# Slot products of the first pair behind the output products of the second, and TensorE's fillers moved

**Trace summary.** The page is one execution under the profiler, slowest core; times in us unless marked ns, Lnnn a source line. Parts: engine busy times, 40 slices in busy tenths (PEclk is TensorE's granted clock), DMA queues, the critical chain, the costliest instruction groups (busy, mean ns, idle before and its releaser), DMA issues. The chain is left out here.

```text
span 432.3 us, 10539 instructions; the slowest of 8 cores (426.0 to 432.3 us)
## 1 busy us (share of the span) xinstructions
PE 356.2 (82%) x4047; PEld 257.9 (60%) x4047; DVE 325.2 (75%) x757; ACT 225.5 (52%) x485; POOL 181.1 (42%) x198
## 2 busy tenths in 40 slices
PE   0275868888979989889989884989989977989996
PEld 0263747876759868679767663556656544544353
DVE  2676686697888888797878788888999887791332
ACT  1336685666876859768478663266634213220131
POOL 4232573217551144722154522744778763650100
PEclk9988798899998999989999999898999995986978
DMA  6599996258167084440610300000000000000001
GB/s 142 101 217 114 225 242 164 81 108 187 60 169 186 6 170 177 125 117 3 129 24 4 93 3 10 2 0 0 2 0 3 2 0 0 2 0 2 0 0 47
DMA packets 18707, 31.53 MB, mean 73 GB/s; under 512 B 3274, under 2 KB 12209, under 8 KB 18402
## 3 DMA queue, kind: packets, MB, share of 16 engines
q1 hardware_dynamic: 18078, 29.24, 29.3%
q10 hardware_dynamic: 388, 1.24, 1.2%
q0 software_dynamic: 192, 0.39, 0.5%
HBM read 30.25 MB, written 0.50 MB: 71 GB/s over the span
## 5 line engine op out<-in xcount | busy, mean ns | idle before, releaser
L1258 POOL TENSOR_TENSOR shift<-key_bias,neg_max 128x384 bf16<-128x384 bf16 x64 | 56.5, 913 | 59.0 <-DVE neg_max L1059 59.0
L2083 POOL TENSOR_TENSOR y<-y,products 128x328 f32<-128x328 f32 x48 | 60.2, 1254 | 42.2 <-DVE products L2004 41.4
L1554 PE MATMUL quad<-u,wC 128*128 128x328 f16 (+1 forms) x240 | 45.4, 324 | 8.5 <-DVE products L2004 8.2
L1803 ACT ACTIVATE decay<-dt,a_neg 128x326 f32<-128x326 f32 x48 | 26.9, 565 | 48.5 <-DVE factors L2021 47.9
L1554 PE MATMUL quad<-u,wB 128*128 128x328 f16 (+1 forms) x240 | 43.6, 315 | 2.1 <-DVE products L1987 2.1
L2004 DVE TENSOR_TENSOR products<-quad,factors 128x656 f32<-128x656 f32 x45 | 36.8, 817 | 8.5 <-PE quad L1554 8.4
L2021 DVE TENSOR_TENSOR_SCAN factors<-decay,products 128x328 f32<-128x328 f32 x48 | 40.1, 836 | 0.1
L1554 PEld LDWEIGHTS quad<-u,wC 128*128 128x128 f16 (+1 forms) x240 | 22.4, 103 | 25.9 <-DVE products L2004 14.2
L888 ACT ACTIVATE probsT<-txt_scores 128x768 f32<-128x768 f32 x32 | 26.0, 811 | 19.7 <-PE txt_scores L675 18.9
L1554 PEld LDWEIGHTS quad<-u,wB 128*128 128x128 f16 (+1 forms) x240 | 24.2, 101 | 14.3 <-DVE products L1987 2.4
L1059 DVE TENSOR_REDUCE neg_max<-txt_scores 128x6 f32<-128x768 f32 x32 | 29.0, 947 | 3.3 <-PE txt_scores L658 3.3
(11 more groups left out here) (317 smaller groups left out, 894.1 us busy)
## 6 DMA issues: line engine op xcount, KB each, us to landing
w_raw<-in_w SPq DMA_DIRECT2D x12, 192.0 KB
w_raw<-in_w SPq DMA_DIRECT2D x4, 576.0 KB
stage<-in_wB SPq DMA_DIRECT2D x12, 192.0 KB
tok_w<-in_tok_w SPq DMA_DIRECT2D x2, 1152.0 KB, 10.8
stage<-in_wC SPq DMA_DIRECT2D x12, 192.0 KB
w_qkv_raw<-in_wqkv SPq DMA_DIRECT2D x9, 240.0 KB
tok_xT<-in_tok_xT SPq DMA_DIRECT2D x2, 912.0 KB, 13.0
w_raw<-in_w SPq DMA_DIRECT2D x4, 384.0 KB
```

The source lines that it names most:

```text
L1258: nc.gpsimd.tensor_tensor(shift[:, r], key_bias[:, g % B:g % B + 1, :].to_broadcast([P, 3, S]), neg_max[:, r].unsqueeze(2).to_broadcast([P ...
L1554: last = nc.tensor.matmul(bank[:, 0:W2T], w[0:r, piece, a, at], u16[0:r, j, b, :], start=(k == 0), stop=(k == len(PASSES) - 1))
L1803: nc.scalar.activation(decay[:, n % 2, :, 1:], dt[:, j, segment(n)].rearrange("p (s t) -> p s t", s=2)[:, :, 1:], ACT.Exp, scale=a_neg[:, ...
L2083: nc.gpsimd.tensor_tensor(total, total, cstate_of(m), ALU.add).then_inc(s_acc, 1)
```

**Timings so far.**

| what | value |
|---|---|
| time, median of three runs | 434.97 us (434.79 to 436.85) |
| the profiled execution's own time | 434.06 us |
| its span on the slowest core | 432.3 us (all cores 426.0 to 432.3) |
| PE busy | 356.2 us, 82% |
| DVE busy | 325.2 us, 75% |
| ACT busy | 225.5 us, 52% |
| POOL busy | 181.1 us, 42% |
| mean granted TensorE clock of the cores | 0.926 to 0.937 |

**Task.**

```python
# state-space layer: h = h + attn(layernorm(h)), 192 channels, 16 states, K = 4
s = s * exp(dt_e * A) + dt_e * B_tt * u_t[..., None]      # a scan over 164 tokens
y = sum(C_tt * s, axis=-1) + D * u_t
y = y * sigmoid(v)
h = h + (y @ Wo + bo)
# slot layer: h = h + ffn(layernorm(h))
Xn = l2_normalize(X, axis=-1)
logits = einsum('bmd,dnp->bmnp', Xn, sp)
D = softmax(logits, axis=1)                                # over the tokens
C = softmax(logits.reshape(b, m, n * p), axis=2).reshape(b, m, n, p)
X_tilde = einsum('bmd,bmnp->bnpd', Xn, D)                  # the slot products
H = gelu(einsum('bnpd,ndh->bnph', X_tilde, W_down) + b_down, approximate=False)
Y_tilde = einsum('bnph,nhd->bnpd', H, W_up) + b_up
Y = einsum('bnpd,bmnp->bmd', Y_tilde, C)
```

**Patch.** In the last pair, `back_x` of the first pair moves from right behind the scan to behind `back_op` of the second pair, and writes bank 2 instead of bank 4; `back_op` then waits for the copy of the previous pair's transposed weights (`ct`) instead of the copy of its slot products (`xt`). Two fillers go ahead of unit 22 and four ahead of unit 23 of the last pair. The six fillers behind the scan become nine, into bank 0. The fillers ahead of the last `back_T` go from 28 to 16.

```diff
             U_BANK, V_BANK, DT_BANK = (6, 2), 4, 6
+            X_BANK, FILLED = (2, 4), {22: 2, 23: 4}
...
                         pe.wait_ge(K["yg"], 2 * j + seg + 1)
-                        pe.wait_ge(K["xt"], j)
+                        pe.wait_ge(K["ct"], j)
                         pe.wait_ge(K["dT"], j)
...
                     def back_x(j):
                         pe.wait_ge(K["ct"], j + 1)
                         pe.wait_ge(K["dT"], j + 1)
+                        bank = pb[X_BANK[j]]
                         for s in range(2):
                             for m, (lo, hi) in enumerate(((0, P), (P, D))):
-                                out = pb[4][0:hi - lo, m * 2 * SLOTS + s * SLOTS:m * 2 * SLOTS + (s + 1) * SLOTS]
+                                out = bank[0:hi - lo, m * 2 * SLOTS + s * SLOTS:m * 2 * SLOTS + (s + 1) * SLOTS]
...
                         for n in range(UNITS):
                             m = UNITS * j + n
+                            if n in FILLED and last_pair:
+                                keep_busy(pb[7], FILLED[n])
                             if n in back and not first:
                                 back[n][0](j - 1, *back[n][1:])
...
                         if last_pair:
                             unit_products(ALL_UNITS)
-                        if not first:
-                            keep_busy(pb[7], 6)
-                            back_x(j - 1)
+                            keep_busy(pb[0], 9)
...
                     for seg in range(2):
                         back_op(NPAIR - 1, seg)
-                    for piece, n in ((back_T, 28), (back_logits, 3), (back_token_logits, 2), (back_T3, 14), (back_x, 2)):
+                    back_x(0)
+                    for piece, n in ((back_T, 16), (back_logits, 3), (back_token_logits, 2), (back_T3, 14), (back_x, 2)):
                         keep_busy(pb[0], n)
                         piece(NPAIR - 1)
```

More of the change, by code:

```diff
@@ L1790, in back_xt @@
                         act.wait_ge(K["x"], j + 1)
-                        nc.scalar.copy(xt0[:, bass.ds(2 * j, 2), :], pb[4][:, 0:2 * SLOTS].rearrange("p (s k) -> p s k", s=2))
+                        bank = pb[X_BANK[j]]
+                        nc.scalar.copy(xt0[:, bass.ds(2 * j, 2), :], bank[:, 0:2 * SLOTS].rearrange("p (s k) -> p s k", s=2))
                         nc.scalar.copy(xt1[0:D1, bass.ds(2 * j, 2), :],
-                                       pb[4][0:D1, 2 * SLOTS:4 * SLOTS].rearrange("p (s k) -> p s k", s=2)).then_inc(K["xt"], 1)
+                                       bank[0:D1, 2 * SLOTS:4 * SLOTS].rearrange("p (s k) -> p s k", s=2)).then_inc(K["xt"], 1)
                     def scan_steps(j, first, last_pair):
```

**Estimate beforehand.** TensorE was taken to bound a serial tail after the last scan units. Earlier output products gain 1.3 us with the clock not kept, 5 us fully kept; about 3.6 us was taken, giving 431.4 us, range 428.6 to 434.2.

**After the run.** The kernel now needs 1.4% less time.

Over 20 runs of each the changed kernel took 430.19 us in the median (425.76 to 439.93), the kernel before 435.64 us (431.45 to 441.77). The ratio is 0.9856 with a 95% interval of 0.9827 to 0.9884, a gain of about 6.3 us by the ratio (5.45 us by the medians). The profiled execution took 427.27 us, with a span of 425.5 us on its slowest core (418.6 to 425.5 us by core). The medians are over all 20 executions, while the ratio leaves out slow ones, in some of which the cores of one die showed a lower clock; so a ratio is not quite the quotient of the medians.

A forecast was written before the change was run, and what follows sets the result against it.

The forecast's parts named there:

- The order holds the output products back by 1.7 us: Behind the last scan units: output products start 1.7 us late by order alone; moving slot products gains at least 1.3 us.
- The output products take between 3.8 and 6.5 us, by the clock: Second pair's sixteen output products: 6.52 us at clock 0.56, against 3.8 us for the first pair's; gain expected between.
- The forecast's best case: Output products at fully kept clock: they end near 393.5 us, a gain of 5 us.
- Six fillers ahead of the last units and no narrow slot products in between may keep the clock up: TensorE before the output products: both may keep the clock up; gain 5 us if fully kept, 1.3 if not.
- The slot products move into time in which TensorE only fills, and fewer fillers pay for them: Behind the output products, while VectorE normalises: slot products and copy fit there, fillers cut to pay; later stages keep lengths.
- The way to lose: Early fillers delay last products, low clock moves into transposes, logits, expert products: near 437.5 us; slower by over 0.5%: 0.07.

**Why the prediction was right.**

The main cause of the gain is the order: the first pair's slot products and their copy no longer stand ahead of the second pair's output products. These then start 2.92 us earlier, counted from the end of their operand `yg`, and run at the full clock, in 3.94 us for 6.57. With the move, its own bank and 16 fillers ahead of the transposes, but without the six fillers ahead of the last units and with six behind the scan, the stretch from the end of `yg` to the end of the span fell from 42.43 to 37.57 us (mean of eight cores). That is 4.86 of the whole change's 5.41 us, and this kernel took 429.3 us, ratio 0.9864.

- **The order holds the output products back by 1.7 us, and their start gains 1.3 to 2.8 us.** Right, at its upper end. The output products started 1.71 us behind the end of their operand before, and start 1.21 us ahead of it now, released by its first half: 2.92 us. The nine fillers behind the scan, forecast to end 0.5 us behind it at the low clock's pace or 1.1 us ahead at a faster one, took 2.10 us at the full clock and were done before the first half was there.
- **The output products take between 3.8 and 6.5 us, by the clock.** Right as a mechanism, sized too small. The forecast took a value in between, a gain of 3.6 us in all. The clock was kept on all eight cores, the products went from 6.57 to 3.94 us, and the end of the products came 5.54 us earlier. This is the mis-sized term. The forecast's best case was itself a little short: a start 2.8 us earlier and products of 3.8 us instead of 6.5 make 5.5 us, and it was put at 5.
- **431.4 us.** The measured median, 430.19 us, lies 1.2 us from it and inside the range, partly by luck: the gain was 6.3 us by the ratio for the 3.6 forecast, but the kernel before took 435.64 us over 20 runs and not the 434.97 that the forecast started from.
- **Six fillers ahead of the last units and no narrow slot products in between may keep the clock up.** The second half of this is what mattered in the output products, the first is not. With the fillers added to the kernel before, the clock held through the last units on every core and fell in the output products on every core (5.82 us for 3.94), and the kernel took 433.46 us, ratio 0.9964. With the whole change less these six, and six behind the scan, the low clock stayed in the last units on seven of eight cores, and the output products still took 3.85 us. With wide fillers in the place of the slot products and no early ones, the output products took 3.84 us on every core even where they started as late as before. With the slot products still ahead but in a bank of their own, so that the gap for the copy was gone, the clock fell in the output products on seven of eight cores.
- **The slot products move into time in which TensorE only fills, and fewer fillers pay for them.** Right. The transposes start 7.33 us behind the end of the output products, 7.24 before. With 28 fillers kept they started 9.95 us behind, and the stretch from `yg` to the end was 0.9 us longer.
- **The way to lose: the low clock only moves into the stages behind, and the kernel ends near 437.5 us.** It did move, but on six of eight cores first into the fillers ahead of the transposes, which start only 0.1 us later for it. The stages behind did not all keep their lengths, as the forecast had them: the last slot products ran 0.80 us faster than before, the expert and output stage 0.90 us slower, a sum of 0.1 us.

What makes the clock fall behind the slot products isn't settled. With 18 wide fillers behind the scan and the slot products moved behind the output products, no fall followed close behind them on seven of eight cores; in the changed kernel none followed on two. With the slot products ahead in a bank of their own, none followed on one core, and its output products took 3.94 us. So they are part of the cause and not all of it.

**What to carry to other kernels.**

Where one engine runs independent pieces in program order, place those whose result is needed late behind the piece that another engine waits for, and give them an output buffer of their own so that no copy has to be waited for; here that, with the fillers cut to make room, was 4.9 of 5.4 us. Count a moved piece twice: for its own time, and for the clock that the piece behind it then gets (2.9 and 2.6 us here). Take the moved piece's time out of the fillers where it lands, and count fillers in time at the lower clock, not in number.

**What the runs showed of the hardware.**

The output products, 16 of 192 columns in 32-bit, take 3.84 to 3.94 us at a granted clock of 1.00 and 6.5 to 6.7 us when most of them run at 0.50.

The clock fell while TensorE was busy: around the fall at the head of the output products in the kernel before it was busy 0.70 and 0.85 us of two successive microseconds, and in the kernel with the slot products in their own bank it was busy throughout, and the clock fell there too. What stood ahead was the run of narrow 32-bit products of 32 columns, 2.2 us long. Wide products in their place kept the clock at 1.00 through the output products on all eight cores. The narrow run isn't enough by itself: one core of the kernel with the slot products in their own bank had it ahead and kept the clock at 1.00, and on two cores of the changed kernel the clock stayed at 1.00 behind the narrow run too.

The clock shows at the end of the tail too. The expert and output stage has the same instructions everywhere. With 28 fillers ahead of the transposes it took 12.6 us at a mean clock of 0.80, with 18 behind the scan 12.9 us at 0.77, and in the changed kernel 14.3 us at 0.64 (means of eight cores). So a delay of 2.3 to 2.6 us upstream cost only 0.9 to 1.0 at the end. Why the clock is better there was not tried.
